# Six local transformer layers: ScalarE's table loads, squares and affine steps in another order around the GELUs

### What is the reference?

```python
def ffn_layer(x, g, bln, W1, b1, W2, b2):
    mu = x.mean(-1, keepdims=True)
    var = ((x - mu) ** 2).mean(-1, keepdims=True)
    xn = (x - mu) / jnp.sqrt(var + 1e-05) * g + bln
    hg = xn @ W1 + b1                    # 256 -> 2 x 682
    a, gate = jnp.split(hg, 2, -1)
    return a * jax.nn.gelu(gate, approximate=False) @ W2 + b2
for i in range(DEPTH):                   # DEPTH = 6
    x = attn_layer(shift_tokens(x), Wqkv[i], q_scale[i], k_scale[i], Wo[i]) + x
    x = ffn_layer(shift_tokens(x), ln_g[i], ln_b[i], W1[i], b1[i], W2[i], b2[i]) + x
```

### Which lines change?

The two loads leave the helpers `rstd` and `gelu` and stand in the order of ACT itself; `gelu` can do a part of its six pieces. A log-exponent load stands ahead of the first square and ahead of `rstd(2)` and `rstd(3)`, a GELU load behind `rstd(1)`, `rstd(2)` and `rstd(3)`. square(1) comes ahead of scale_and_bias(0); square(2), square(3) and scale_and_bias(2) stand between GELUs.

```diff
                         def rstd(g):
-                            nc.scalar.preload_act_table_set(LNEXP)
                             act.wait_ge(s.var_in_psum, n0 + g + 1)
...
-                        def gelu(g):
-                            nc.scalar.preload_act_table_set("gelu_and_others")
-                            for m in range(FM):
+                        def gelu(g, first=0, end=FM):
+                            for m in range(first, end):
                                 act.wait_ge(s.gate_in_psum, FM * (n0 + g) + m + 1)
...
+                        nc.scalar.preload_act_table_set(LNEXP)
                         square(0)
                         rstd(0)
+                        square(1)
                         scale_and_bias(0)
-                        square(1)
                         rstd(1)
+                        nc.scalar.preload_act_table_set("gelu_and_others")
                         scale_and_bias(1)
+                        gelu(0, 0, 1)
                         square(2)
-                        gelu(0)
+                        gelu(0, 1)
+                        nc.scalar.preload_act_table_set(LNEXP)
                         rstd(2)
+                        nc.scalar.preload_act_table_set("gelu_and_others")
+                        gelu(1, 0, 1)
                         square(3)
+                        gelu(1, 1, 2)
                         scale_and_bias(2)
-                        gelu(1)
+                        gelu(1, 2)
+                        nc.scalar.preload_act_table_set(LNEXP)
                         rstd(3)
+                        nc.scalar.preload_act_table_set("gelu_and_others")
                         scale_and_bias(3)
                         gelu(2)
                         gelu(3)
```

### What does the profiler show before the change?

The page is one execution under the profiler, slowest core; times in us unless marked ns, Lnnn a source line. Parts: engine busy times, 40 slices in busy tenths (PEclk is TensorE's granted clock), DMA queues, the critical chain, the costliest instruction groups (busy, mean ns, idle before and its releaser), DMA issues. The chain is left out here.

```text
span 4201.6 us, 68839 instructions
## 1 busy us (share of the span) xinstructions
PE 3815.5 (91%) x26876; PEld 2095.3 (50%) x26887; DVE 2480.0 (59%) x3451; ACT 1901.5 (45%) x3526; POOL 1636.1 (39%) x1428
## 2 busy tenths in 40 slices
PE   6768976889999999999999999999999999998755
PEld 4433433546644565446654566446654466545422
DVE  4564545578822886258842788238862588424533
ACT  3554543556632664336633465326643366324411
POOL 0520321066710775137730576116741377300045
PEclk9989987999999999999999999999999999999877
DMA  4000000021110111101120111101101011100396
GB/s 150 1 20 23 0 1 11 21 76 32 31 62 13 28 29 23 62 22 29 29 74 0 33 29 31 62 16 28 29 20 62 23 31 29 50 0 11 107 278 192
DMA packets 95681, 185.74 MB, mean 44 GB/s; under 512 B 14089, under 2 KB 46593, under 8 KB 94337
## 3 DMA queue, kind: packets, MB, share of 16 engines
q1 hardware_dynamic: 87152, 169.28, 13.7%
q0 software_dynamic: 6144, 9.44, 1.2%
q10 hardware_dynamic: 2064, 2.62, 0.2%
HBM read 112.45 MB, written 20.09 MB: 32 GB/s over the span
## 5 line engine op out<-in xcount | busy, mean ns | idle before, releaser
L1713 PE MATMUL PS<-locw,X 128*128 128x512 f32 x2304 | 1058.1, 596 | 30.0 <-PEq L133 13.2
L1996 POOL TENSOR_TENSOR locm<-locm 128x512 f32<-128x512 f32 x384 | 488.4, 1272 | 546.5 <-DVE locm L1930 546.0
L1713 PEld LDWEIGHTS PS<-locw,X 128*128 128x128 f32 x2304 | 408.4, 191 | 428.5 <-issue 353.3
L2002 POOL TENSOR_TENSOR locm<-locm,locrn 128x512 f32<-128x512 f32 x384 | 392.4, 1043 | 434.5 <-ACT locrn L1837 434.5
L2115 PE MATMUL PS<-locxn,locw 128*128 128x512 f32 x960 | 428.2, 604 | 19.9 <-DVE loch L2238 19.9
L2009 POOL TENSOR_TENSOR locpr<-locpr,locrs 128x512 f32<-128x512 f32 x384 | 391.0, 1039 | 132.3 <-DVE locrs L1959 116.3
L1871 ACT ACTIVATE locva<-PS 128x512 f32<-128x512 f32 x192 | 114.7, 597 | 623.1 <-PE PS L1772 563.3
L1928 DVE TENSOR_TENSOR locm<-PS,loctab 128x512 f32<-128x512 f32 x384 | 265.3, 691 | 191.0 <-ACT locsq L1827 191.0
L2238 DVE SCALAR_TENSOR_TENSOR loch<-PS,locvec,locgl 128x512 f32<-128x512 f32 x144 | 106.8, 749 | 354.8 <-PE PS L2115 265.2
L2115 PEld LDWEIGHTS PS<-locxn,locw 128*128 128x128 f32 x960 | 183.3, 193 | 262.0 <-issue 232.2
L1930 DVE TENSOR_TENSOR locm<-PS,loctab 128x512 f32<-128x512 f32 x384 | 261.1, 680 | 0.0
(11 more groups left out here) (330 smaller groups left out, 6415.8 us busy)
## 6 DMA issues: line engine op xcount, KB each, us to landing
locve<-locva SPq DMA_DIRECT2D x372, 128.0 KB, 2.3
locw<-in_L2f_wqkv SPq DMA_DIRECT2D x36, 512.0 KB, 9.5
BIG<-in_L3f_gu SPq DMA_DIRECT2D x16, 768.0 KB, 9.7
moe_sums<-none SPq DMA_DIRECT2D x2, 4352.0 KB, 23.0
locw<-in_L2f_w SPq DMA_DIRECT2D x6, 1386.0 KB
BIG<-moe_sums SPq DMA_DIRECT2D x16, 512.0 KB, 9.6
moewp<-in_L3f_gu SPq DMA_DIRECT2D x10, 768.0 KB, 15.8
loctab<-in_L2f_tabs SPq DMA_DIRECT2D x6, 1024.0 KB, 12.2
```

Of the source, the lines that this page charges most:

```text
L1713: mm = pe.matmul(PS[:, o % 2, :], k.X[:, j, at - j:at - j + P], W[:, j, col:col + G], start=j == 0, stop=j == KD - 1)
L1996: pool.tensor_tensor(M1[:, j, :], M1[:, j, :], M2[:, x, :], ALU.add).then_inc(s.paired, 1)
L2002: pool.tensor_tensor(heads(M1[:, j, :]), heads(M1[:, j, :]), RN[:, i, x, :].unsqueeze(2).to_broadcast([P, 8, HD]), ALU.mult).then_inc(s.re ...
```

### How long did it take before?

| what | value |
|---|---|
| median of 3 runs | 4206.19 us (4205.8 to 4213.05) |
| the profiled execution's own time | 4203.48 us |
| its span, from the first to the last instruction | 4201.6 us |
| PE busy | 3815.5 us |
| DVE busy | 2480.0 us |
| ACT busy | 1901.5 us |
| POOL busy | 1636.1 us |
| mean granted clock of PE | 0.961 of full speed |

### What happened to the run time?

New time over old: 0.9938, so faster.

| | median us | lowest to highest | runs |
|---|---|---|---|
| before | 4206.38 | 4205.8 to 4214.39 | 5 |
| after | 4188.69 | 4171.91 to 4191.82 | 5 |

The ratio of after to before on record is 0.9938, 95% interval 0.992 to 0.9956: faster by about 26 us, where 29.7 (ratio 0.9929) was forecast. The medians of the table are only 17.7 us apart (their quotient is 0.9958), and the record doesn't say how its ratio weighs the runs; so of this comparison it is safe to say faster, by 18 to 26 us. The time lies inside the range of 4166 to 4190, near its upper end and 12 us above the 4176.5 forecast.

What follows compares the result with a forecast made beforehand. TensorE was taken as the bound, held twice a layer by a GELU on ACT. 6 x (0.65 + 2.99) = 21.8 plus 7.8 of clock gives 29.7 us: 4206.19 to 4176.5, range 4166 to 4190.

Steps and rivals of the forecast that it cites:

- What bounds: Local layers' feed-forward: TensorE, 91% busy, is held at L2115 12 times by DVE's GELU product, 19.9 us in all.
- Pause 1: TensorE's stop before m=2 of up(0), waiting for group 0's GELU 0: goes, 0.65 us a layer.
- pause 2: TensorE's stop before m=2 of up(1), waiting for group 1's GELU 0: goes, 2.99 us a layer.
- reserve at m=2: In up(1), TensorE could go on at 1743.4 but is due at 1745.08: 1.7 us in hand.
- Costs put at nothing: On ACT, removed loads bring zero of themselves; moved squares and loads cost zero, hidden in waits or behind TensorE's work.
- reserve of 3 us at m=3: In up(1), GELU 1's product, queued behind square(3), is ready 3 us before TensorE needs it.
- Clock: TensorE's slower clock behind the second stop in four layers: 7.8 us gained; boundary loss left at one, possibly 0 to 8.5.
- rival 1: Local layers: the pauses go but TensorE's clock loss stays; gain 21.8 us, 4184.4; chance 0.14.
- Rival 2: ACT: extra loads around square(2) and square(3), four a layer; about 4190 if half of pause 2 is left; chance 0.06.
- Rival 3: up(1): pause 2 stays whole because something other than ACT holds the product; gain 3.9 us, 4202; chance 0.04.
- Rival 4: up(1): GELU 1 behind a late square(3) stops TensorE at m=3; slower, about 4214 at 8 us late; chance 0.02.
- The drain: ACT table switch: the skill's 2.66 us includes a 1.38 drain, not seen in the trace; otherwise gain 3 to 4 smaller.

Runs made afterwards that it cites:

- pause_filled: first_pause plus three matmuls whose result nobody reads, on TensorE between m=1 and m=2 of up(1): 4208.39 us, ratio to before 0.9989.
- loads_only: Before's order of squares, affine steps and GELUs, with only the table loads placed as in the change: 4182.44 us, ratio to before 0.9919.
- order_only: The changed kernel's order with eight table loads a layer, as before had: 4189.63 us, ratio to before 0.9941.
- loads_60: The changed kernel with square(2) and square(3) each between a log-exponent and a GELU load, ten loads a layer: 4186.98 us, ratio to before 0.9938.
- delay_seven: The changed kernel with seven GELU loads, each followed by a one-column activation, ahead of square(3): 4229.85 us, ratio to before 1.0038.
- first_pause: The change only up to the GELUs of group 0, before's order and loads from rstd(2) on: 4207.75 us, ratio to before 0.9986.
- delay_8: The changed kernel with eight more GELU loads in a row between GELU 0 of group 1 and square(3): 4180.94 us, ratio to before 0.992.

### Why was the prediction right, and where it was off?

- *What bounds.* Right. The 12 waits of L2115 were the whole mechanism; with them gone the blocks are 137.22 or 137.23 in every profile of the change's order.
- *Pause 1 and pause 2.* Right in mechanism, and in size to 0.1 us each: 137.98 - 137.22 = 0.76 with pause 1 alone (0.65 forecast) and 140.31 - 137.22 = 3.09 with pause 2 alone and no slow clock (pause_filled; 2.99 forecast). The gap to the next record is as forecast; the 24 records behind a pause take 10.57 where 17.33 - 6.86 = 10.47 is the beat. The forecast left this 0.1 out, 1.2 us in twelve pauses. In loads_only 1.4 of pause 2 went, where 1.28 was reckoned. Of the reserve at m=2, forecast at 1.7 us, 1737.80 - 1735.21 - 0.80 = 1.8 was measured. Next in line is DVE's centre(3), as said.
- *Costs put at nothing.* Right: the loads that go bring nothing by themselves and square(1), square(2) and square(3) cost nothing (the blocks are 137.22 in order_only and loads_60 too). The reserve of 3 us at m=3 is confirmed by delay_seven, whose pause came out at the 6.6 us that this reserve gives.
- *Clock.* The term that was mis-sized. The 7.8 us behind pause 2 did go, and the blocks gained 30.9 (29.7 forecast). "One boundary in five lost 1.7 us so ... I leave it at one" is the step that failed: the changed kernel lost three, four and two of five in its three profiles, 1.7 to 5 us more than before's, inside the bound of 8.5 that the prediction kept. It is rival 1 in part. With it the local layers are 26.0 to 29.6 us shorter than in before's one profile (30.9 by the blocks, 1.3 to 4.9 given back in the halves); the ratios 0.9938, 0.9935 and 0.9933 say 26 to 28 us, the medians 17.7, 21.6 and 26.3. pause_filled fits the reading that a loss taken away in one place comes back at the next, but does not prove it.
- *The absolute time.* 4176.5 against 4188.69. The profiled execution, 4171.91, lies 2 us below the 4173.8 forecast for one; it was the fastest of five, so that it came so near is in part luck. Up to 5 us of the 12 can be the clock above. The rest is not placed, since only one of the five executions has a profile. Most of it probably lies outside the local layers: the anchor was three runs with a median of 4206.19 when later groups of before gave 4211.2 to 4211.9, and the two profiles of one kernel above differ by 22 us ahead of 860 and behind 3770 us. Why these stages vary by so much was not studied.
- *Rival 2.* No extra loads: six lines with six each. And had there been 24 more, they would have been free. *Rival 3* is out. *Rival 4* is real as a mechanism, with the price and the reserve stated (delay_seven), but the change stays 3 us short of it.
- *The drain.* The Trainium skill's 2.66 us for a switch (ScalarE: Activation LUTs, "What ACT_TABLE_LOAD costs") does not show in any profile here. Where nothing else is waited for, the next activation starts 1.29 to 1.42 us after its load, over all the profiles.

### What carries over to other kernels?

When TensorE is held by a short chain through another engine, ask which instructions stand between the input's arrival and the one that TensorE needs, and put everything else behind that one: here GELUs pulled ahead of squares and affine steps took out 3.8 us a layer. The number of table loads did not matter, their place did: moving them alone took out 2.2 of the 3.8. A lower clock seen behind a pause is not a fixed price of that pause: without the pause a loss of the same size may stand at another idle stretch of the loop, as in pause_filled, so put a bound on it and look for it there. Compare times only with runs of before on the same chip, and don't read an effect out of one profile when equal kernels differ by 24 us.

### What did the runs show of the hardware?

- In some profiles the slow stretches of TensorE's clock fall at the same place layer after layer: behind the pause and at none of the five boundaries in first_pause and delay_seven, at all five boundaries and never in the block in pause_filled, nowhere in these places in loads_only, each time 1.5 to 1.8 us. It is no rule: the changed kernel lost clock at two to four boundaries of five, and before lost none in two of its six blocks, and in its first 3.0 behind the pause and 1.7 at the boundary. At a boundary where the clock fell the engine had been idle for 1.76 us, but so it had at the others; with 0.30 us there, it fell at none of ten.
- Of eight table loads in a row without an activation between them one ran (delay_8); the same load again behind an activation stays (delay_seven, and the load ahead of the last group in before).
- The 24 us between two profiles of one kernel: 8.9 ahead of the local layers, 13.2 behind them, 1.6 inside.
